# Scan stage: another order of the norm's product, the projection and the contraction on TensorE

### Which function is being tuned?

```python
def step(h, inp):
    dA_t, dB_t, x_t, C_t, t = inp
    h = h * dA_t + dB_t * x_t[:, :, None]
    nrm = jnp.sqrt(jnp.sum(h * h, axis=(1, 2), keepdims=True))
    fac = jnp.minimum(20.0 / (nrm + 1e-08), 1.0)
    h = jnp.where(t % 10 == 0, h * fac, h)
    y = jnp.einsum('bdn,bn->bd', h, C_t) + D_param * x_t
    return (h, y)
_, ys = jax.lax.scan(step, h0, xs)
x_ssm = jnp.swapaxes(ys, 0, 1)
x_out = x_ssm * (gate * jax.nn.sigmoid(gate)) @ W_out.T
return x + scale * x_out
```

### What does the change do?

On TensorE the sum of squares (`norm`) moves ahead of the drive of step t + 2. The contraction of the last tile moves from behind the drive to the beginning of the tile's first step; where a norm falls on such a step (t % 20 == 0), it goes behind the drive and the projection. The projection moves from the step t % 4 == 1 to t % 4 == 0, behind the drive, and ScalarE's copy of its result from t % 4 == 2 to t % 4 == 1. The places in the count of N's readers follow.

```diff
         def norm_at(t):
-            return t // STEPS + max(t - 3, 0) // 4 + max(t - 6, 0) // 4
+            return t // STEPS + max(t - 3, 0) // 4 + max(t - 5, 0) // 4
 ...
         def project_at(j):
-            return 2 * j + 1 + norms_until(4 * j + 9)
+            return 2 * j + 1 + norms_until(4 * j + 8)
 ...
             for t in range(L):
                 j = t // 4
+                if t % STEPS == 0:
+                    norm(t)
+                elif t % 4 == 0:
+                    contract(j - 1)
                 if t + 2 < L:
                     drive(t + 2)
-                if t % STEPS == 0:
-                    norm(t)
                 if t == 0:
                     direct(0)
-                if t % 4 == 0 and j:
+                if t % 4 == 0 and j > 1:
+                    project(j - 2)
+                if t % 20 == 0 and j:
                     contract(j - 1)
-                if t % 4 == 1 and j > 1:
-                    project(j - 2)
                 if t % 4 == 2 and j:
                     direct(j)
                     turn(j - 1)
 ...
                 if t + 1 < L:
                     decay_exp(t + 1, 0)
                     decay_exp(t + 1, 1)
-                if t % 4 == 2 and j > 1:
+                if t % 4 == 1 and j > 1:
                     projected(j - 2)
                 if t % STEPS == 0:
                     norm(t)
```

### What did one profiled run look like?

How to read it: one execution, slowest core, us unless ns; L and a number is a source line. 1 busy time by engine, 2 the same in 40 slices (tenths; PEclk the granted TensorE clock), 3 DMA queues, 4 the chain that set the end, 5 groups by cost and what they waited for, 6 DMA issues and landing times. The chain is left out here.

```text
span 1876.2 us, 33368 instructions
## 1 busy us (share of the span) xinstructions
PE 1525.7 (81%) x10392; PEld 918.8 (49%) x10392; DVE 1470.8 (78%) x2711; ACT 1090.5 (58%) x1772; POOL 1303.3 (69%) x868
## 2 busy tenths in 40 slices
PE   3888888788888885888888888888888478787866
PEld 1444444444444443555555555555545256565652
DVE  3777787877777755888888888888888567878767
ACT  1344444344444444788788888888788355555534
POOL 5888888888788865788887887878878434333300
PEclk8999999999999996887888878888788688998978
DMA  4465555566655448555555555555555321212002
GB/s 135 114 204 155 152 162 158 154 170 174 181 189 173 147 147 208 139 138 144 141 141 141 141 141 150 137 139 147 143 149 138 98 69 45 67 45 67 2 1 90
DMA packets 275110, 245.50 MB, mean 131 GB/s; under 512 B 22832, under 2 KB 245040, under 8 KB 274992
## 3 DMA queue, kind: packets, MB, share of 16 engines
q1 hardware_dynamic: 274992, 244.05, 46.7%
HBM read 159.56 MB, written 84.41 MB: 130 GB/s over the span
## 5 line engine op out<-in xcount | busy, mean ns | idle before, releaser
L973 POOL TENSOR_TENSOR s_z<-s_a,s_dtb 128x1024 f32<-128x1024 f32 x256 | 596.5, 2372 | 9.0 <-DMA s_dtb<-dt 9.0
L998 PE MATMUL s_U<-s_dtx,s_bd 32*128 32x256 f32 x2048 | 334.6, 450 | 102.7 <-DVE s_h L1164 71.1
L1149 DVE TENSOR_TENSOR s_a<-s_h,s_dA 128x512 f32<-128x512 f32 x512 | 327.0, 679 | 33.7 <-ACT s_dA L1088 33.1
L998 PEld LDWEIGHTS s_U<-s_dtx,s_bd 32*128 32x128 f32 x2048 | 199.3, 208 | 209.4 <-DVE s_h L1164 121.2
L1164 DVE TENSOR_TENSOR s_h<-s_a,s_U 128x512 f32<-128x512 f32 x460 | 293.4, 678 | 0.0
L1088 ACT ACTIVATE s_dA<-s_z 128x512 f32<-128x512 f32 x512 | 286.3, 592 | 11.7 <-DVE s_a L1149 5.9
L1080 ACT ACTIVATE s_z<-s_z 128x1024 f32<-128x1024 f32 x256 | 267.0, 1043 | 5.8 <-POOL s_z L973 5.8
L555 ACT ACTIVATE m_sl<-m_gu 128x512 f32<-128x512 f32 x144 | 85.8, 596 | 305.5 <-PE m_gu L394 305.2
L328 POOL TENSOR_TENSOR m_hid<-m_hb,m_cb 128x512 f32<-128x512 f32 x128 | 173.7, 1357 | 86.2 <-DVE m_hb L663 81.6
L1042 PE MATMUL s_Y<-s_h,s_cd 128*32 128x256 f32 x2048 | 187.7, 531 | 0.2 <-DVE s_h L1164 0.2
L663 DVE TENSOR_TENSOR m_hb<-m_sl,m_gu 128x512 f32<-128x512 f32 x128 | 87.8, 686 | 97.9 <-ACT m_sl L555 93.3
(11 more groups left out here) (180 smaller groups left out, 2672.7 us busy)
## 6 DMA issues: line engine op xcount, KB each, us to landing
m_cb<-cs SPq DMA_DIRECT2D x64, 512.0 KB, 8.5
bcd<-m_bcd SPq DMA_DIRECT2D x32, 1024.0 KB, 10.5
s_dtb<-dt SPq DMA_DIRECT2D x256, 128.0 KB, 2.9
s_dtx<-dtx SPq DMA_DIRECT2D x128, 128.0 KB, 3.0
s_bd<-bcd SPq DMA_DIRECT2D x128, 128.0 KB, 3.1
s_cd<-bcd SPq DMA_DIRECT2D x256, 64.0 KB, 2.8
G<-m_G SPq DMA_DIRECT2D x16, 512.0 KB, 3.0
xc<-m_xc SPq DMA_DIRECT2D x16, 512.0 KB, 10.7
```

Source lines behind the costliest of these rows:

```text
L973: pool.tensor_tensor(z[:, t % ZR].rearrange("p (n d) -> p n d", n=4), a16[:], dtb[:, j % RING, t % 4].unsqueeze(1).broadcast_to([P, 4, DI] ...
L998: mm = pe.matmul(U[:, t % 2, n // 2, n % 2 * DI:(n % 2 + 1) * DI], bd[r, s, q, n % 2 * P:(n % 2 + 1) * P], dtx[r, s, q], start=True, stop= ...
L1149: v.tensor_tensor(a[:, at], h[:, (t - 1) % HR, at], dA[:, at], ALU.mult).then_inc(v_ok.sem, 1)
```

### How fast was the old version?

| What | Value |
|---|---|
| median of 3 runs (lowest to highest) | 1880.28 us (1877.54 to 1883.88) |
| the profiled execution: own time; span of its trace | 1878.02 us; 1876.2 us |
| VectorE busy in the span | 1470.8 us (78%) |
| TensorE busy in the span | 1525.7 us (81%) |
| ScalarE, GpSimd busy | 1090.5 us (58%), 1303.3 us (69%) |
| drive's matmuls (L998) | 2048, 334.6 us |
| state times dA (L1149) | 512 of 679 ns each |
| state plus drive (L1164) | 460 of 678 ns each |
| contraction (L1042) | 2048 matmuls, 187.7 us |

### What happened to the run time?

Change in run time: +5.0%.

The kernel became slower: 1978.4 us median (1966.68 to 1979.4) against 1880.61 us; the ratio is 1.0504, 95% interval 1.0479 to 1.0529. The profiled execution's span grew from 1876.2 to 1976.9 us, and the granted TensorE clock, averaged over the run, fell from 0.874 to 0.827.

What follows compares the result with a forecast made beforehand. VectorE was taken to set the scan's pace, with its idle time to be won: 25 (norm) + 20 (exponential) + 6 (gate) - 8 (TensorE) = 43 us, giving 1837 us, between 1819 and 1862 us.

Steps and rivals of the forecast that it cites:

- the contraction no longer stands in front of the projection: On TensorE in the scan: with projection and copy a step earlier, a reason given for winning 20 us on late exponentials.
- the 20 us to be won on the exponentials: VectorE's waits for ScalarE's exponential, 24.8 us in 30 times, were to shrink by 20 us through the earlier projection and copy.
- The term of the sum that missed most: A charge of 8 us: tighter TensorE, and in every second norm step the contraction behind a later drive and the projection.
- The norm, forecast 25 us: VectorE's wait for the norm's sum: the product ahead of the drive starts 1.0 us sooner in each of 25 norms.
- The gate, forecast 6 us: VectorE's wait for the contraction ahead of the gate: starting nearly a step earlier in four tiles of five frees 6 of 8.6 us.
- The rival: A 3.08 us contraction ahead of the drive makes VectorE wait 1.3 us in 51 tiles: about 1895 us; slower had chance 0.07.

### Why was the prediction wrong?

**The main cause.** The change made the scan's TensorE late for VectorE, by two things together. The contraction and the projection both moved a step ahead, closer behind the direct product (the input's own share of the output) and the turn, and at TensorE's lower clock this row of work is too long for the drive and the copy that wait behind it. And the norm's product, ahead of the drive, leaves TensorE idle until the squares are ready; the clock falls behind that idle time and, with the rest of the change in place, stays low for longer (0.72 in the middle of the scan, 0.84 before). All three parts of the change took the kernel from about 1880 to 1978.4 us. With the contraction alone put back it took 1859.8 us, with the projection alone put back 1874.0, with the norm's product alone put back 1925.5. With everything left in place and the idle time filled by four unread products it took 1884.2 us, at a clock of 0.87; the filling only adds work, so what it won came through the clock. With the norm first, then, moving the contraction early alone wins 28 us (1902.1 to 1874.0), moving the projection early, with the contraction behind it, wins 42 us (1902.1 to 1859.8), and doing both costs 76 us.

**How it costs.** At the lower clock a contraction takes 3.64 us, the drive behind it 2.08 and the projection 1.22, without a gap. VectorE, whose four steps take 9.9 us undisturbed, waits for the drive (71.2 us in 32 waits, none before), and ScalarE, whose list is fixed, waits up to 5.8 us for the projection that it must copy, so that the exponentials behind the copy come late as well (44.9 us, 24.8 before). A tile at that clock took TensorE 14.9 us. Each of the 32 waits for the drive came behind a contraction of 2.84 us or more, where one at the full clock takes 1.93. Before the change 21 of the 64 contractions took over 3.4 us as well, but behind the drive, and VectorE never waited for it. With the projection put back 27.2 us of waiting for the drive are left, with the contraction put back none.

**The step that failed: "the contraction no longer stands in front of the projection".** The forecast said that the copy's wait would ease because projection and copy move a step ahead. The contraction moved ahead with them: contraction, drive, projection is the order before and after. What changed is what stands ahead of the contraction: the direct product and the turn had two drives between them and it, at which TensorE waited for VectorE, and now have one (in the slow tile turn, drive, contraction, drive and projection run without a gap). That this nearness is what makes the row late is read from the order; the runs show only that both moves together are needed. The copy's wait grew from 100.0 to 157.3 us, and the 20 us to be won on the exponentials became 20 us lost. With the contraction put back the exponentials' wait was gone altogether, so the mechanism was sound and its condition wasn't met. The term of the sum that missed most hangs on the same row of work: 8 us were charged for a tighter TensorE and the later contraction of some tiles, and the waits for the drive alone came to 71.2 us.

**The norm, forecast 25 us.** Its wait fell by 13.9 us (42.9 to 29.0). Moved alone, the product wins 3.3 us of this wait (and the kernel loses 23 us), because the squares then come late behind the copy; with the early projection and the contraction behind it, 33.4 us. The norms on the third step of a tile, whose squares stood right behind the copy, show it: they waited 22.3 us before, 24.1 with the product alone moved and 1.8 with the projection early and the contraction behind it. The forecast counted the wait that goes away on VectorE and not the one that comes on TensorE: 61.1 us of idle time ahead of the product, 8.4 before.

**The clock was taken as given.** Between 800 and 1440 us of the span the granted clock was 0.84 before, 0.72 after and 0.87 with the idle time filled. In one norm of the trace TensorE idled 2.51 us and the drive went from 1.13 to 2.08 us; with the filling it stayed at 1.13. After the change 23 of the 26 waits for the squares began at the full clock, and in all 23 the clock fell during the wait or right behind the product; with the filling that was so for 2 of 21. The Trainium skill (TensorE: Matmul & The Clock Gate, section HAM oscillation — how this bites in real kernels) tells of a kernel whose waits in each tile let the clock fall, so that the next tile starts slow; these rows agree, with a wait for ScalarE in place of one for data.

But the clock did not fall more often. In the clock's records of the whole scan it fell 44 times before and was low for 260 of 743 us; after the change it fell 37 times and was low for 460 of 836 us. With the norm's product alone moved, TensorE idled 51.4 us ahead of it, and the clock was low for 276 of 762 us, nearly the share of before. What the change as a whole lengthened is the time until the clock came back.

**The gate, forecast 6 us.** Its wait rose from 11.7 to 27.1 us: where norm and contraction share a step (t % 20 == 0), the contraction stands last, and 12 of the 13 waits lie there. With the contraction alone moved early, and in those steps left ahead of the projection, it fell to 2.1 us.

**The rival named the right wait, and priced it too low.** In the forecast's way to a slower kernel, a contraction at 3.08 us ahead of the drive was to cost 1.3 us in 51 tiles, 66 us, with all winnings kept, and was given a chance of 0.07. The wait for the drive came to 71.2 us; the winnings went too. But an early contraction was not enough: moved alone, it made VectorE wait 31.4 us for the drive and left the time at 1881.0 us. And 3.08 us was a contraction in which the clock rose, since the drive behind it took 1.13 us; one wholly at the lower clock takes 3.64. TensorE's 80 to 89% of busy time in these slices, against a charge of 8 us, was the warning: 14.9 us of work at the lower clock doesn't fit into 9.9.

What stays open: what brings the clock back, and so why it stayed low for longer. Contraction and projection first without the norm's product had a clock of 0.75 between 800 and 1440 us, though TensorE idled less ahead of the norm (24.1 us), so the norm's idle time isn't all of it. The early projection without either other part wasn't tried.

### What carries over to other kernels?

When one engine's work is moved earlier, list the whole new order of that engine between two deliveries that others wait for, and price it at the lower clock that the profile shows, not at the mean. Parts that win alone can lose together: here two that win 28 and 42 us cost 76 us when both are made. An operation that has to wait, moved ahead of work that doesn't, opens idle time on its own engine, which that work had filled; look for it beforehand.

### What did the runs show of the hardware?

Added work made the changed kernel faster: four unread products in each of 26 norms raised the granted clock of the run from 0.827 to 0.889 and took 94 us off, from 1978.4 to 1884.2 us.

The number of times that the clock falls is no measure of what it costs: 37 falls with 460 us at the lower level in the slower kernel, 44 falls with 260 us in the faster one.

A full TensorE did not by itself bring the clock back: in four windows of 5 us each it was busy for 5.00 us, as the profile counts it, at a granted clock of 0.50. The Trainium skill (TensorE: Matmul & The Clock Gate, section What's actually happening) says that activity releases the throttle; in this stretch it did not, and the rows decide.
